# Second layer norm of a transformer block on VectorE and ScalarE alone, with its transposes one matmul group later

## What was changed

The layer norm of a tile becomes two passes of VectorE: (x - mean) times `cbb`, then times 1/std plus `sbb`; GpSimd has no part in it. The absolute maximum follows at once, ahead of the next tile's residual. The tiny scale operations stand between the two halves of the next residual. ScalarE now takes the rounding constant off (a second pass after the one that adds it). TensorE transposes tile tt - 2 after the fourth bank of tile tt instead of after the second. `dg1` has two buffers.

```diff
@@ sync_program
-                e.wait_ge(a_h2, tt + 1)
+                e.wait_ge(v_h2, 2 * tt + 1)
@@ slot_free, first four weight tiles
-                e.wait_ge(v_cb, 8)
-                e.wait_ge(p_sb, 8)
+                e.wait_ge(v_h2, 2 * NTT)
@@ gpsimd_program
-        e.wait_ge(cs_ld, 32)
-        for tt in range(NTT):
-            e.wait_ge(v_cb, tt + 1)
-            e.tensor_tensor(out=h2b[tt % 2][:, :], in0=h2b[tt % 2][:, :], in1=sbb[:, :],
-                            op=ALU.add).then_inc(p_sb)
-        e.wait_ge(v_q, NTT)
+        e.wait_ge(a_qs, NTT)
@@ vector_program
+        def modulate(tt):
+            h2 = h2b[tt % 2][:, :]
+            if tt == 0:
+                e.wait_ge(cs_ld, 32)
+            if tt >= 2:
+                e.wait_ge(a_qs, tt - 1)
+            e.wait_ge(v_ag2, tt + 1)
+            e.scalar_tensor_tensor(out=h2, in0=part(xres, tt % 2, 2048), scalar=mv[:, 0:1],
+                                   in1=cbb[:, :], op0=ALU.subtract, op1=ALU.mult).then_inc(v_h2)
+            e.wait_ge(a_std2, tt + 1)
+            e.reciprocal(out=mv[:, 3:4], in_=mv[:, 2:3]).then_inc(v_rs2)
+            e.wait_ge(v_rs2, tt + 1)
+            e.wait_ge(v_h2, 2 * tt + 1)
+            e.scalar_tensor_tensor(out=h2, in0=h2, scalar=mv[:, 3:4], in1=sbb[:, :],
+                                   op0=ALU.mult, op1=ALU.add).then_inc(v_h2)
+            e.wait_ge(v_h2, 2 * tt + 2)
+            if tt:
+                e.wait_ge(v_tk, 6 * tt)
+            e.tensor_reduce(out=tk[:, 1:2], in_=h2, axis=AX.X, op=ALU.max,
+                            apply_absolute_value=True).then_inc(v_mx2)
...
-        def quantise(tt):
-            e.wait_ge(a_qm, tt + 1)
-            e.tensor_scalar_add(out=qtb[tt % 2][:, :], in0=h2b[tt % 2][:, :],
-                                scalar1=-MAGIC).then_inc(v_q)
...
         for tt in range(NTT + 1):
             if tt < NTT:
-                residual(tt)
+                residual(tt, 0)
             if tt:
                 token_scale(tt - 1)
             if tt < NTT:
-                e.wait_ge(a_std2, tt + 1)
-                if tt:
-                    e.wait_ge(a_h2, tt)
-                e.reciprocal(out=mv[:, 3:4], in_=mv[:, 2:3]).then_inc(v_rs2)
-                e.wait_ge(v_rs2, 2 * tt + 1)
-                e.tensor_scalar(out=tk[:, 0:1], in0=mv[:, 0:1], scalar1=mv[:, 3:4], scalar2=-1.0,
-                                op0=ALU.mult, op1=ALU.mult).then_inc(v_rs2)
-            if tt:
-                quantise(tt - 1)
-            if tt < NTT:
-                if tt == 0:
-                    e.wait_ge(cs_ld, 32)
-                e.wait_ge(a_h2, tt + 1)
-                e.tensor_tensor(out=h2b[tt % 2][:, :], in0=h2b[tt % 2][:, :], in1=cbb[:, :],
-                                op=ALU.mult).then_inc(v_cb)
+                residual(tt, 1)
+                stats2(tt)
+                modulate(tt)
             if tt >= 2:
                 put_du(tt - 2)
-        put_du(NTT - 1)
@@ scalar_program
-        def norm2(tt):
-            e.wait_ge(v_rs2, 2 * tt + 2)
-            if tt >= 2:
-                e.wait_ge(v_q, tt - 1)
-            e.activation(out=h2b[tt % 2][:, :], in_=part(xres, tt % 2, 2048), func=AF.Identity,
-                         scale=mv[:, 3:4], bias=tk[:, 0:1]).then_inc(a_h2)
...
+        def quantise(tt):
+            e.wait_ge(v_tk, 6 * tt + 4)
             e.activation(out=h2b[tt % 2][:, :], in_=h2b[tt % 2][:, :], func=AF.Identity,
                          scale=tk[:, 6:7], bias=cst[:, 2:3]).then_inc(a_qm)
+            e.wait_ge(a_qm, tt + 1)
+            e.activation(out=qtb[tt % 2][:, :], in_=h2b[tt % 2][:, :], func=AF.Identity,
+                         bias=cst[:, 3:4]).then_inc(a_qs)
...
         for tt in range(NTT + 1):
             if tt:
-                square2(tt - 1)
+                quantise(tt - 1)
+            if tt >= 2:
+                copy_q(tt - 2)
             if tt < NTT:
                 e.wait_ge(v_ag2, tt + 1)
                 e.activation(out=mv[:, 2:3], in_=mv[:, 1:2], func=AF.Sqrt,
                              bias=cst[:, 0:1]).then_inc(a_std2)
-            if tt:
-                scale2(tt - 1)
-            if tt < NTT:
-                norm2(tt)
-            if tt >= 2:
-                copy_q(tt - 2)
+                square2(tt)
         copy_q(NTT - 1)
@@ tensor_program
-                if tt >= 2 and c == 1:
+                if tt >= 2 and c == 3:
                     transpose_q(tt - 2)
```

More of the change, by code:

```diff
@@ L207, in build @@
     xo += [sb("xob%d" % i, [128, 512], F32, 197 + 2 * i) for i in range(4)]
-    dg1 = sb("dg1", [128, 128], F32, 207)
+    dg1 = [sb("dg1a", [128, 128], F32, 207), sb("dg1b", [128, 128], F32, 205)]
     assert base + int(207.5 * 1024) <= nc.sbuf_top
@@ L236, in build @@
     v_ws, v_ev, v_x2, v_bn2, v_ag2 = sem("v_ws"), sem("v_ev"), sem("v_x2"), sem("v_bn2"), sem("v_ag2")
-    v_rs2, v_cb, v_mx2, v_tk, v_q = sem("v_rs2"), sem("v_cb"), sem("v_mx2"), sem("v_tk"), sem("v_q")
+    v_rs2, v_h2, v_mx2, v_tk = sem("v_rs2"), sem("v_h2"), sem("v_mx2"), sem("v_tk")
     v_dg, v_du = sem("v_dg"), sem("v_du")
@@ L242, in build @@
         sem("a_rope"), sem("a_silu"), sem("a_std"), sem("a_ln"), sem("a_exp"))
-    a_abs, a_std2, a_h2, a_sq2 = sem("a_abs"), sem("a_std2"), sem("a_h2"), sem("a_sq2")
+    a_abs, a_std2, a_qs, a_sq2 = sem("a_abs"), sem("a_std2"), sem("a_qs"), sem("a_sq2")
     a_rt, a_qm, a_q12, a_mg, a_su, a_sqh, a_bd = (
         sem("a_rt"), sem("a_qm"), sem("a_q12"), sem("a_mg"), sem("a_su"), sem("a_sqh"), sem("a_bd"))
-    p_sb, p_sq, p_init = sem("p_sb"), sem("p_sq"), sem("p_init")
+    p_sq, p_init = sem("p_sq"), sem("p_init")
     pe_mod, pe_ln, pe_g, pe_s, pe_t = (
@@ L507, in vector_program @@
         e.memset(cst[:, 2:3], MAGIC)
+        e.memset(cst[:, 3:4], -MAGIC)
         e.memset(tab[:, 3:4], 10000.0)
@@ L685, in vector_program, with residual, stats2 @@
                         axis=AX.X, op=ALU.add).then_inc(v_ws)
-        def residual(tt):
+        def residual(tt, c):
             xt = part(xres, tt % 2, 2048)
[L689 to L698, removed]
+            if c == 0:
+                e.wait_ge(xr_ld[tt % 2], 16 * (tt // 2 + 1))
+            e.wait_ge(pe_wo, 4 * tt + 2 * c + 2)
+            if tt or c:
+                e.wait_ge(v_x2, 2 * tt + c)
+            e.tensor_tensor(out=atmp[:, :], in0=part(PA, c, 1024), in1=part(gab, c, 1024),
+                            op=ALU.mult).then_inc(v_ev)
+            e.wait_ge(v_ev, 2 * tt + c + 1)
+            e.tensor_tensor(out=part(xt, c, 1024), in0=part(xt, c, 1024), in1=atmp[:, :],
+                            op=ALU.add).then_inc(v_x2)
+        def stats2(tt):
+            xt = part(xres, tt % 2, 2048)
             e.wait_ge(v_x2, 2 * tt + 2)
             if tt:
-                e.wait_ge(v_ag2, tt)
+                e.wait_ge(v_h2, 2 * tt)
             for c in range(4):
@@ L706, in residual @@
             e.bn_aggr(out=mv[:, 0:2], in_=st[:, :]).then_inc(v_ag2)
+        def modulate(tt):
[18 more added lines that the diff above has]
+                            apply_absolute_value=True).then_inc(v_mx2)
         def token_scale(tt):
             n = 6 * tt
-            e.wait_ge(p_sb, tt + 1)
-            e.tensor_reduce(out=tk[:, 1:2], in_=h2b[tt % 2][:, :], axis=AX.X, op=ALU.max,
-                            apply_absolute_value=True).then_inc(v_mx2)
             if tt == 0:
@@ L726, in token_scale @@
             e.reciprocal(out=tk[:, 5:6], in_=tk[:, 4:5]).then_inc(v_tk)
+            if tt:
+                e.wait_ge(a_qm, tt)
+            e.wait_ge(v_tk, n + 3)
+            e.tensor_scalar(out=tk[:, 6:7], in0=tk[:, 5:6], scalar1=tk[:, 3:4], scalar2=127.0,
+                            op0=ALU.mult, op1=ALU.mult).then_inc(v_tk)
             e.tensor_scalar(out=d1c[:, tt:tt + 1], in0=tk[:, 4:5], scalar1=wsm[:, 0:1],
@@ L730, in token_scale @@
                             scalar2=1.0 / 127.0, op0=ALU.mult, op1=ALU.mult).then_inc(v_tk)
-            e.wait_ge(v_tk, n + 3)
-            e.tensor_scalar(out=tk[:, 6:7], in0=tk[:, 5:6], scalar1=tk[:, 3:4], scalar2=127.0,
-                            op0=ALU.mult, op1=ALU.mult).then_inc(v_tk)
-        def quantise(tt):
-            e.wait_ge(a_qm, tt + 1)
-            e.tensor_scalar_add(out=qtb[tt % 2][:, :], in0=h2b[tt % 2][:, :],
-                                scalar1=-MAGIC).then_inc(v_q)
-            e.wait_ge(v_tk, 6 * tt + 4)
-            if tt:
-                e.wait_ge(pe_du, tt)
-            e.tensor_scalar_mul(out=dg1[:, :], in0=idf[:, :],
+            if tt >= 2:
+                e.wait_ge(pe_du, tt - 1)
+            e.wait_ge(v_tk, n + 5)
+            e.tensor_scalar_mul(out=dg1[tt % 2][:, :], in0=idf[:, :],
                                 scalar1=d1c[:, tt:tt + 1]).then_inc(v_dg)
@@ L805, in gate_mult @@
                                    in1=mxb[:, :], op0=ALU.mult, op1=ALU.max).then_inc(v_mx)
+        e.wait_ge(a_qs, NTT)
         make_tern(0)
+        put_du(NTT - 1)
         make_tern(1)
```

(11 more changed lines are left out.)

## The computation

```python
x = x + ga * attention(h)
h = _layernorm(x, axis=-1) * (1 + cb) + sb          # (x - m) / sqrt(v + 1e-5)
x = x + gb * ffn(h)

def bitlinear(x, w):
    xn = rmsnorm(x)                                   # x * rsqrt(mean(x*x) + 1e-6)
    xq = activation_quant(xn)                         # round(xn * 127/max|xn|) / scale, per token
    wq = weight_quant(w)                              # -1, 0, 1 times a scale
    return einsum('bsi,oi->bso', xq, wq)

def ffn(x):
    return bitlinear(silu(bitlinear(x, w1)) * bitlinear(x, w2), w3)
```

## Where the time went without the edit

| | |
|---|---|
| time of the kernel, undisturbed run | 2988.34 us |
| profiled execution: its time, its span | 2988.49 us, 2986.9 us |
| busy share over the span: PE, DVE, ACT, POOL | 82%, 66%, 45%, 28% |
| first output-projection matmul (L1233), first feed-forward matmul (L1257) on the chain of waits | 1349.74 us, 1563.19 us |
| 1450 to 1475 us: PE, DVE, ACT, POOL busy | 17.52, 18.68, 8.49, 5.41 us |
| L1214, 16 transposes of a tile, and L1220, its scale matmul (timeline) | 1.92 us, 0.74 us |
| L694, one half out of PSUM times `gab` | mean 1221 ns |
| L697, 16 of them: shortest, median, longest | 1225, 1226, 4506 ns |
| L703, one of a tile's four statistics | mean 681 ns |
| L492, GpSimd's add of `sbb` | mean 4510 ns |
| L1233, 500 matmuls: shortest, median, longest | 376, 379, 634 ns |

### One profiled run, no edit

How to read it: one execution, slowest core, us unless ns; L and a number is a source line. 1 busy time by engine, 2 the same in 40 slices (tenths; PEclk the granted TensorE clock), 3 DMA queues, 4 the chain that set the end, 5 groups by cost and what they waited for, 6 DMA issues and landing times.

```text
span 2986.9 us, 40676 instructions; the slowest of 8 cores (2966.3 to 2986.9 us)
## 1 busy us (share of the span) xinstructions
PE 2463.9 (82%) x13740; PEld 1245.7 (42%) x14000; DVE 1979.2 (66%) x2374; ACT 1341.5 (45%) x1635; POOL 829.6 (28%) x669
## 2 busy tenths in 40 slices
PE   0177899899899975737649999999999976799998
PEld 0143455455455543423324444444444432344443
DVE  2563777777777775755767777777777758964343
ACT  0032445445454543422346666666666642223332
POOL 1014566546656554401112222222222210000000
PEclk9988999999999998868869999999999997999999
DMA  9943767876867768773226666766766653354663
GB/s 184 193 146 63 194 184 190 219 192 184 201 175 198 198 184 193 193 202 127 85 88 236 233 232 226 235 222 233 227 228 232 221 192 113 113 175 150 225 190 121
DMA packets 152461, 552.25 MB, mean 185 GB/s; under 512 B 16944, under 2 KB 24752, under 8 KB 145600
## 3 DMA queue, kind: packets, MB, share of 16 engines
q1 hardware_dynamic: 136128, 465.73, 46.1%
q0 software_dynamic: 16128, 83.89, 17.3%
HBM read 612.71 MB, written 20.74 MB: 212 GB/s over the span
## 4 chain that ended last, share of the span: by engine, by line
PE 56%; DVE 19%; DMA 9%; issue 9%; ACT 3%; another core or an unknown queue 2%; POOL 1%; SPq 1%; DVEq 0%; ACTq 0%; POOLq 0%
PE PA L1257 15%; PE PC L1257 7%; PE PB L1257 7%; PE PC L1124 7%; DMA absr<-w 7%; DVE nm L663 5%; PE PA L1294 4%; PE PC L1117 3%; DVE qt L852 2%; DVE ptr L653 2%; PE PC L1294 2%; PE PB L1294 2%; PE PA L1233 2%; PE PA L1174 2%
## 5 line engine op out<-in xcount | busy, mean ns | idle before, releaser
L785 DVE TENSOR_SCALAR tern<-wld 128x1024 bf16<-128x1024 f32 x384 | 373.5, 996 | 414.7 <-ACT wld L1050 295.4
L1050 ACT ACTIVATE wld<-wld,cst,rws 128x1024 f32<-128x1024 f32 x384 | 463.6, 1234 | 348.2 <-DMA wld<-w 347.3
L989 ACT ACTIVATE pex<-PA,nm 128x2048 bf16<-128x2048 f32 x128 | 251.9, 1968 | 465.6 <-DVE nm L666 358.8
L1257 PE MATMUL PA<-q,tern 128*128 128x512 bf16 x2007 | 446.1, 380 | 7.1 <-DVE tern L789 5.0
L501 POOL TENSOR_TENSOR sqacc<-sqacc,ubuf 128x1024 f32<-128x1024 f32 x64 | 196.3, 3067 | 719.8 <-ACT ubuf L1059 719.8
L1124 PE MATMUL PC<-h_sb,wrg 128*128 128x512 bf16 x1486 | 346.8, 383 | 17.7 <-DMA wrg<-wk 10.3
L663 DVE TENSOR_REDUCE nm<-PA 128x1 f32<-128x2048 f32 x128 | 292.5, 2285 | 85.2 <-PE PA L1174 85.1
L1257 PEld LDWEIGHTS PA<-q,tern 128*128 128x128 bf16 x2048 | 201.0, 98 | 247.1 <-issue 7.0
L1294 PE MATMUL PA<-tern,hff 128*128 128x512 bf16 x1004 | 240.8, 392 | 40.2 <-DVE hff L855 37.8
L453 POOL TENSOR_TENSOR rt<-raw,sinT 32x512 f32<-32x512 f32 x96 | 118.9, 1238 | 443.5 <-ACT raw L946 435.3
L1117 PE MATMUL PC<-wvb,h_sb 128*128 128x512 bf16 x983 | 227.1, 379 | 9.0 <-DVE modacc L623 4.4
(11 more groups left out here) (189 smaller groups left out, 3281.4 us busy)
## 6 DMA issues: line engine op xcount, KB each, us to landing
wld<-w SPq DMA_DIRECT2D x512, 512.0 KB, 5.1
absr<-w SPq DMA_DIRECT2D x256, 512.0 KB, 6.5
wrg<-wmr POOLq DMA_DIRECT2D x64, 512.0 KB, 10.3
mring<-wmc POOLq DMA_DIRECT2D x8, 2048.0 KB, 50.7
xrg<-x SPq DMA_DIRECT2D x16, 1024.0 KB, 8.9
wvb<-wv POOLq DMA_DIRECT2D x4, 2048.0 KB, 19.9
wrg<-wk POOLq DMA_DIRECT2D x16, 512.0 KB, 8.4
wrg<-wq POOLq DMA_DIRECT2D x16, 512.0 KB, 11.8
```

Of the source, the lines that this page charges most:

```text
L785: e.tensor_scalar(out=part(tn, hf, 1024), in0=part(wld, ring_of(tau, hf) % 4, 1024), scalar1=MAGIC, scalar2=-1.0, op0=ALU.subtract, op1=AL ...
L989: e.activation(out=part(pex, u % 2, 2048), in_=PA[:, :], func=AF.Exp, bias=nm[:, 4 + u % 4:5 + u % 4], scale=SCALE_S, accum_out=lsum[:, u ...
L1050: e.activation(out=part(wld, n % 4, 1024), in_=part(wld, n % 4, 1024), func=AF.Identity, scale=rws[:, col:col + 1], bias=cst[:, 2:3]).then ...
L1257: i = e.matmul(part(us[f % 2], th, 512), part(tn, kc, 128), q12[:, kc * OWN + th * 512:kc * OWN + (th + 1) * 512], start=(kc == 0), stop=( ...
```

## A guess before measuring

The prediction took a loop through all engines, 24.0 us per tile, to bound the stage; six periods saving 38 us and the tail 8 make 46, so 2988 - 46 = 2942 us, between 2926 and 2968.

## Timing with the edit

Change in run time: -1.6%.

The changed kernel takes 2944.14 us (median of 11 runs, lowest 2936.55). Against the kernel before the ratio is 0.9841, with a 95% interval of 0.9828 to 0.9854: 1.6% or about 47 us faster (0.0159 x 2988). Ratios in this document are of undisturbed runs, since in some executions the cores of one die show a lower clock and the time is some per cent longer; the medians given hold all runs.

The account below looks back on a forecast made before the run.

Parts of the forecast that it names:

- The loop of 24.0 us: In the stage from 1349.7 to 1563.2 us, a round of waits through all engines, claimed to bound it per tile.
- VectorE becomes the limit: In the changed stage the slower engine, VectorE, sets about 17.6 us a tile instead of 24.0; six periods save 38 us.
- The items named: VectorE's work per tile: PSUM halves 2.45, adds 2.45, statistics 3.0, modulating passes and maximum 6.9, tiny operations and gaps 2.6 us.
- the first tile's period: Start of the stage: claimed to gain nothing, since the first tile may wait for `cbb` and `sbb`.
- The stretched adds: VectorE's adds in a tile: a few of 4.5 us overlap GpSimd's add, which goes; two adds then take 2.45 us.
- TensorE needs 17.4 us a tile: TensorE's work per tile: 64 matmuls 14.8 us, transposes 1.92 and the scale matmul 0.5 to 0.74.
- The tail: From the last tile's residual to the first feed-forward matmul: from 34.9 us to about 26.5, 8 less.
- What follows: The part behind the stage: bound by matmuls at full clock, it moves along.
- The danger: Denser stage costs TensorE its clock: 512 matmuls at 634 ns add 130 us, giving 3072 us; slower by over 2%: 0.03.
- the sum, 46 us: Whole saving forecast for the kernel: 38 us from six tile periods and 8 from the tail, 2988 to 2942 us.

## Looking back

### Why the prediction was right, and where it was off

The main cause of the measured 1.6% (47 us) is that a tile of the second layer norm fell from 24.0 to 17.14 us, because two limits that lay close behind each other were lifted at once. The first was TensorE's transposes in the middle of a tile, which held up the third and fourth bank. Moving only them in the old kernel took the tile to 21.1 us. The second was VectorE's own work with one add stretched from 1.23 to 4.30 us by GpSimd. Cutting only GpSimd's add in the old kernel left the tile at 24.0 us and gained 0.2%. Both edits together gave 18.05 us and 1.4%, nearly the whole gain and about 21 us more than the two alone add up to.

- *The loop of 24.0 us through ScalarE's copy and the transposes is what bounds the old stage.* Right as a whole: with the transposes alone moved in the old kernel, VectorE's wait of 3.07 us for TensorE was gone. But the reason it gave, that the copies stood behind the layer norm, names only one of two waits. In the changed kernel with the transposes alone put back after the second bank, ScalarE no longer held them, and a tile still took 23.8 us, held by the small scale matmul that waited 5.79 us for VectorE's copy. In the old kernel that hold lay right behind the first: the copy ended at 1447.84 us and the scale matmul began at 1448.01. By these rows, freeing ScalarE's copies without moving the transposes would have brought next to nothing; this was not run. The prediction did not see this second hold; it did no harm because the change moves the transposes too.
- *VectorE becomes the limit, at 17.6 us a tile, six tiles saving 38 us.* Right in kind and near in size: it is busy 23.05 us of 25 and the tile takes 17.14. (The items named, 2.45, 2.45, 3.0, 6.9 and 2.6 us, add up to 17.4 and not to the 17.5 written.) From the first matmul to the last tile's residual the profiled core took 178.6 us before (1349.74 to 1528.31) and 135.8 after (1353.42 to 1489.22), so 42.8 us were saved. Of the 4.4 us more, 2.7 are 0.46 us in each of six tiles; the first tile's period gained 1.0 us and the way to the first residual 0.75, where nothing was expected.
- *The stretched adds, "a few of 4.5 us", go away.* Right that they go: the mean is now 1226 ns. But they were half of all, one in each tile (7 of the 14 in the stretch, 4.29 to 4.51 us), and a mean of 2792 ns beside 1226 says as much. The Trainium skill, "SBUF — State Buffer", section "Who interferes with whom", says that a VectorE instruction with two SBUF inputs contends with a GpSimd instruction that reads SBUF, and that the pair of ports they share is an exclusive lock. The trace agrees: GpSimd's add ran from 1447.79 to 1452.30, the add that started at 1449.08 ended at 1453.38, about one add of 1.23 us after it, while the multiply that reads PSUM and one SBUF tile took its usual 1.22 us beside GpSimd. With GpSimd's add cut to 8 columns in the old kernel, the VectorE add took 1.23 us.
- *TensorE needs 17.4 us a tile.* Too much: the transposes, priced at the old 1.92 us, took 1.06 us in the busier stage, and the scale matmul 0.46 (0.74 before). It did not matter, since VectorE was the slower.
- *The tail falls from 34.9 to 26.5 us.* It fell to 27.4 on the profiled core. With GpSimd's add cut in the old kernel it was 30.6, so 4.3 us are that add, and 3.2 us of the 7.5 came from the rest of the new order, which was not split further.
- *What follows, bound by matmuls at full clock, moves along.* Right that it moves along: the part behind the stage took 1423.4 us against 1421.9, medians of the cores. The reason holds only for part of it: in the old kernel TensorE was busy for 59.7 of each 60 us from 1600 to 2440 us, at a granted clock of 1.00, but from 2500 to 2620 us it was busy for 46 to 47 of 60 and VectorE for 56.4.
- *The danger, a lower clock from the denser stage.* It did not come; the opposite did. The granted clock in 1450 to 1475 us was 1.00, where the old kernel had 0.86.

That the sum, 46 us, met the measured 47 so closely is in part luck: on the profiled cores the tiles gave 4.4 us more than forecast and the tail 0.9 less, so the stage gave 50.2 us, and about 3 us of these do not show in the time. In the two profiles the first matmul of the stage came 3.7 us later and what follows took 2.3 us longer; why was not looked into. What the two passes of VectorE by themselves brought, beyond freeing GpSimd, is small: 18.05 to 17.14 us a tile, and 168.3 to 161.5 us for the stage. VectorE lost two waits for ScalarE (1.88 and 0.56 us in each tile) and a pass of 1.23, and took on a pass of 2.35. This split was read from the traces and not tried alone.

### What to carry to other kernels

Where no engine is full, list every loop (a round of waits that must close once per tile) and every engine's own work with its length before changing one. Here the loop through the transposes took 24.0 us, VectorE's work with the stretched add 21.1 and without it about 18. Lifting the longest alone gave 3 us a tile, lifting the second alone none, both 6. In an engine that works in order, put work that belongs to an older tile (a transpose, a copy, a small matmul) at the point where the engine has slack against the others, not in front of the matmuls that the next tile waits for. A stretched instruction is worth only what the engine does not wait afterwards: add the wait behind it to the reading.

### What the runs showed of the hardware

Here TensorE's work after several us of idle time ran slower. In the kernel before, the granted clock had a mean of 0.76 while TensorE sat idle before the transposes (1.00 at the start of that time, 0.50 at its end) and was 0.50 (1.2 GHz) just after, and 16 transposes took 1.92 us. In the changed kernel, at 1.00 (2.4 GHz), the same 16 took 1.06:

```profile
1463.50:1470.00 6.50, 0.00 (x0) 0.00 (x0) 3.74 (x12) 4.74 (x3) 0.00 (x0) 0.76 0.00 0
1470.00:1473.00 3.00, 2.46 (x18) 2.23 (x20) 3.00 (x3) 1.16 (x2) 1.11 (x1) 0.50 0.85 281
```

(The busy time by stretch of the kernel before.) The same was seen in the changed kernel with its transposes back: after 5.79 us of waiting, the 32 matmuls of two banks took 9.46 us, at a granted clock of 0.50 up to 1474 us and of 1.00 behind it. The same two banks took 7.21 us in the kernel before (from 1473.07 us), where the low clock fell on the transposes and read 1.00 again from 1474 us. So a wait on TensorE cost more than its length, here about 2.2 us on top of 5.8.
